# Swiglu experts of a four-layer block stack: activations read from the PSUM banks, clip on GpSimd, loops unrolled

**Profiler page.** How to read it: one execution, slowest core, us unless ns; L and a number is a source line. 1 busy time by engine, 2 the same in 40 slices (tenths; PEclk the granted TensorE clock), 3 DMA queues, 4 the chain that set the end, 5 groups by cost and what they waited for, 6 DMA issues and landing times. The chain is left out here.

```text
span 4504.5 us, 75021 instructions
## 1 busy us (share of the span) xinstructions
PE 3843.3 (85%) x30202; PEld 1360.5 (30%) x30202; DVE 3483.0 (77%) x3641; ACT 2700.7 (60%) x4915; POOL 442.0 (10%) x322
## 2 busy tenths in 40 slices
PE   5888886568888958799999999999699588888687
PEld 2222223222222332233333333333344222222333
DVE  5999992489999627698988988987411599999288
ACT  2999994139999922245444445445243199999355
POOL 1000000010000006000000000000012100000055
PEclk6999997769999978899999999999799699999898
DMA  2000000020000010000000000000020200000020
GB/s 63 2 5 5 2 5 4 28 49 2 5 5 5 2 38 25 1 6 6 11 6 6 11 6 6 11 6 11 14 83 21 51 2 5 5 2 5 15 74 28
DMA packets 54331, 71.23 MB, mean 16 GB/s; under 512 B 20176, under 2 KB 32096, under 8 KB 53344
## 3 DMA queue, kind: packets, MB, share of 16 engines
q1 hardware_dynamic: 54000, 66.58, 5.7%
HBM read 55.41 MB, written 8.00 MB: 14 GB/s over the span
## 5 line engine op out<-in xcount | busy, mean ns | idle before, releaser
L625 DVE TENSOR_REDUCE att_tile_max<-psum 128x2 f32<-128x1024 f32 x1536 | 1745.7, 1215 | 66.3 <-PE psum L487 66.1
L607 ACT ACTIVATE att_probs<-psum 128x512 f32<-128x512 f32 x3072 | 1630.5, 597 | 109.5 <-PE psum L499 72.9
L518 PE MATMUL psum<-att_probs,v_ext 128*32 128x256 f32 x12288 | 983.1, 392 | 29.2 <-ACT att_o_sb L592 29.2
L1096 ACT ACTIVATE att_probs<-psum,exp_scale 128x512 f32<-128x512 f32 x1024 | 619.6, 688 | 574.1 <-PE psum L993 574.1
L487 PE MATMUL psum<-k_all,q_all 24*128 24x512 f16 x3072 | 626.9, 405 | 211.1 <-DVE att_tile_max L625 185.3
L1115 DVE TENSOR_REDUCE att_tile_max<-psum 128x2 f32<-128x1024 f32 x512 | 627.1, 1225 | 187.5 <-PE psum L974 179.2
L499 PE MATMUL psum<-q_all,k_all 26*128 26x512 f16 x3072 | 675.2, 387 | 3.8
L1144 DVE TENSOR_TENSOR att_sums<-att_sums,att_probs 128x1024 f32<-128x1024 f32 x448 | 558.0, 1249 | 22.1 <-ACT att_probs L1096 22.1
L1010 PE MATMUL psum<-att_probs,att_v_all 128*64 128x512 f32 x2048 | 495.5, 605 | 0.0
L487 PEld LDWEIGHTS psum<-k_all,q_all 24*128 24x128 f16 x3072 | 145.7, 91 | 892.3 <-DVE att_tile_max L625 844.4
L518 PEld LDWEIGHTS psum<-att_probs,v_ext 128*32 128x32 f32 x12288 | 244.7, 108 | 380.4 <-issue 314.0
(11 more groups left out here) (328 smaller groups left out, 3218.9 us busy)
## 6 DMA issues: line engine op xcount, KB each, us to landing
moe_gate<-gates_dram SPq DMA_DIRECT2D x64, 256.0 KB, 3.2
att_inverse_all<-inv SPq DMA_DIRECT2D x64, 128.0 KB
moe_w<-in_l_w SPq DMA_DIRECT2D x24, 256.0 KB, 6.2
k_all<-k SPq DMA_DIRECT2D x36, 96.0 KB
q_all<-q SPq DMA_DIRECT2D x36, 96.0 KB
k<-proj_parts SPq DMA_DIRECT2D x12, 256.0 KB, 2.1
q<-proj_parts SPq DMA_DIRECT2D x12, 256.0 KB, 2.1
att_inverse_all<-inv SPq DMA_DIRECT2D x48, 64.0 KB
```

Of the source, the lines that this page charges most:

```text
L518: mm = nc.tensor.matmul(psum[32 * j:32 * j + 32, O_BANK, at], v_ext[:, kt, 4 * g + j, :], probs[:, 4 * (s % SLOTS) + j, at], start=kt == 0 ...
L607: nc.scalar.activation(probs[:, 4 * (s % SLOTS) + j, :], psum[:, bank(("score", s, j)), :], ACT.Exp, scale=float(8 ** -0.5) / HALF_SCALE * ...
L625: nc.vector.tensor_reduce(tile_max[:, (p // TT) % 2, j0:j0 + 2, i // CH, i % CH], psum[:, 2 * (n % 2):2 * (n % 2) + 2, :], AX.X, ALU.max). ...
L1096: nc.scalar.activation(probs[:, 4 * (s % SLOTS) + j, :], psum[:, bank(("score", s, j)), :], ACT.Exp, scale=exp_scale).then_inc(ring_taken, 1)
```

**Starting point.**

| | us |
|---|---|
| median of 3 runs | 4505.55 (4504.51 to 4508.1) |
| profiled execution, its own time | 4506.3 |
| profiled execution, span | 4504.5 |

**Computes.**

```python
def _swiglu(h):
    x_glu = jnp.minimum(h[..., ::2], LIMIT)            # LIMIT = 7.0
    x_lin = jnp.clip(h[..., 1::2], -LIMIT, LIMIT)
    return x_glu * jax.nn.sigmoid(ALPHA * x_glu) * (x_lin + 1.0)   # ALPHA = 1.702
...
def body(acc, ew):
    w1, b1, w2, b2, we = ew                            # 8 experts, hidden width 2 x 256
    h = _swiglu(t @ w1 + b1)
    y = h @ w2 + b2
    return (acc + we[:, None] * y, None)
...
return x + y
```

**Patch.** ScalarE takes the sigmoid straight from the gated bank (scale 1.702, bias 1.702 b1, prepared in `b_sig`) and copies the linear bank with the bias plus one (`b_lin`). VectorE forms (bank + b1) * sigmoid into `moe_glu`, without a limit; the limit stands in the last product as a minimum with 7 sigmoid(1.702 * 7). GpSimd clips the linear half between -6 and 8 into `moe_clipped`, and VectorE multiplies the two into `moe_hidden`. VectorE's and GpSimd's work is written as one unrolled sequence over all 32 chunk-experts, in which an expert's output is taken two experts later, also across chunks. The loops of the other engines are unrolled for this kind. The gelu kind keeps its code.

```diff
+GLU_TOP = GLU_LIMIT / (1.0 + float(np.exp(-GLU_ALPHA * GLU_LIMIT)))
...
         def over_chunks(eng, body):
             body(0)
-            with eng.Fori(1, CH) as c:
-                body(c)
+            if kind == "swiglu":
+                for c in range(1, CH):
+                    body(c)
+            else:
+                with eng.Fori(1, CH) as c:
+                    body(c)
...
 TensorE
-                            after(pe, raw_ready, c * NH + 2 * (k // 2 - 1))
+                            after(pe, lin_ready if i % 2 else glu_ready, c * NY + (k // 2 - 1))
...
 ScalarE
-                            after(act, prod_ready, c * NY + (k - 3))
-                            for i, dst in ((0, glu), (1, lin)):
-                                b = e * HB + 2 * i + j
-                                act.wait_ge(h_ready, c * NH + (2 * k + i + 1))
-                                nc.scalar.activation(dst[:, k % 4, :], psum[:, (2 * k + i) % 4, :], ACT.Identity,
-                                                     bias=b1[:, b:b + 1]).then_inc(raw_ready, 1)
-                            if k:
-                                gate_half(c, k - 1)
+                            b = e * HB + j
+                            act.wait_ge(h_ready, c * NH + (2 * k + 1))
+                            after(act, glu_ready, c * NY + (k - 3))
+                            nc.scalar.activation(sig[:, k % 4, :], psum[:, 2 * k % 4, :], ACT.Sigmoid,
+                                                 bias=b_sig[:, b:b + 1], scale=GLU_ALPHA).then_inc(sig_ready, 1)
+                            act.wait_ge(h_ready, c * NH + (2 * k + 2))
+                            after(act, clipped_ready, c * NY + (k - 3))
+                            nc.scalar.activation(lin[:, k % 4, :], psum[:, (2 * k + 1) % 4, :], ACT.Identity,
+                                                 bias=b_lin[:, b + 2:b + 3]).then_inc(lin_ready, 1)
...
 VectorE
+            if kind == "swiglu":
+                nc.vector.tensor_scalar(b_sig[:, :], b1[:, :], GLU_ALPHA, None, ALU.mult).then_inc(b_ready, 1)
+                nc.vector.tensor_scalar(b_lin[:, :], b1[:, :], 1.0, None, ALU.add).then_inc(b_ready, 1)
+
+            def glu_half(k):
+                b = k // 2 % E * HB + k % 2
+                dve.wait_ge(sig_ready, k + 1)
+                after(dve, h_done, k - 3)
+                nc.vector.scalar_tensor_tensor(glu[:, k % 4, :], psum[:, 2 * k % 4, :], b1[:, b:b + 1],
+                                               sig[:, k % 4, :], ALU.add, ALU.mult).then_inc(glu_ready, 1)
+
+            def product(k):
+                dve.wait_ge(clipped_ready, k + 1)
+                dve.wait_ge(glu_ready, k + 1)
+                after(dve, y_part, k - 3)
+                nc.vector.scalar_tensor_tensor(hidden[:, k % 4, :], glu[:, k % 4, :], GLU_TOP, clipped[:, k % 4, :],
+                                               ALU.min, ALU.mult).then_inc(h_done, 1)
...
+            if kind == "swiglu":
+                for n in range(CH * E + 2):
+                    if n < CH * E:
+                        for k in (2 * n, 2 * n + 1):
+                            glu_half(k)
+                            if k:
+                                product(k - 1)
+                    elif n == CH * E:
+                        product(CH * NY - 1)
+                    if n >= 2:
+                        take((n - 2) // E, (n - 2) % E)
+                    if n < CH * E and n % E == 1:
+                        start_total(n // E)
...
 GpSimd
+            def clip(k):
+                pool.wait_ge(lin_ready, k + 1)
+                after(pool, h_done, k - 3)
+                nc.gpsimd.tensor_scalar(clipped[:, k % 4, :], lin[:, k % 4, :], GLU_LIMIT + 1.0, 1.0 - GLU_LIMIT,
+                                        ALU.min, ALU.max).then_inc(clipped_ready, 1)
+
+            if kind == "swiglu":
+                for n in range(CH * E + 2):
+                    if n < CH * E:
+                        clip(2 * n)
+                        clip(2 * n + 1)
+                    if n >= 2:
+                        add_up((n - 2) // E, (n - 2) % E)
+                        if (n - 2) % E == E - 1:
+                            finish((n - 2) // E)
```

More of the change, by code:

```diff
@@ L23 @@
 ROW_UNIT = 2.0 ** 15
+GLU_LIMIT = 7.0
+GLU_ALPHA = 1.702
+GLU_TOP = GLU_LIMIT / (1.0 + float(np.exp(-GLU_ALPHA * GLU_LIMIT)))
 ROW_UNIT_PAIR = float(np.array([0x78007800], np.uint32).view(np.float32)[0])
@@ L1539, in experts @@
         extra = sb("extra", [P, CW])
+        b_sig = sb("b_sig", [P, E * HB])
+        b_lin = sb("b_lin", [P, E * HB])
+        sig = sb("sig", [P, 4, CW])
         glu = sb("glu", [P, 4, CW])
-        sig = sb("sig", [P, 4, CW])
         lin = sb("lin", [P, 4, CW])
-        prod = sb("prod", [P, 4, CW])
+        clipped = sb("clipped", [P, 4, CW])
         w_in = [sem(f"w_in{e}") for e in range(E)]
@@ L1548, in experts @@
         h_ready = sem("h_ready")
-        raw_ready = sem("raw_ready")
         h_done = sem("h_done")
@@ L1556, in experts @@
         x_ready = sem("x_ready")
+        b_ready = sem("b_ready")
+        sig_ready = sem("sig_ready")
         glu_ready = sem("glu_ready")
-        sig_ready = sem("sig_ready")
         lin_ready = sem("lin_ready")
-        prod_ready = sem("prod_ready")
+        clipped_ready = sem("clipped_ready")
         block = ctx.enter_context(nc.Block())
@@ L1615, in chunk @@
                         done = k + 1 if kind == "gelu" else k // 2 + 1
-                        if (kind == "gelu" or j >= 2) and (not isinstance(c, int) or done > OUT_LAG):
+                        if (kind == "gelu" or j >= 2) and (not isinstance(c, int) or c or done > OUT_LAG):
                             out(c, done - 1 - OUT_LAG)
@@ L1624, in _ @@
             act.wait_ge(b_in, 32)
[L1626 to L1630, removed]
+            if kind == "swiglu":
+                act.wait_ge(b_ready, 2)
             def chunk(c):
@@ L1645, in chunk @@
                             n = c * NY + k
-                            after(act, prod_ready, c * NY + (k - 3))
-                            for i, dst in ((0, glu), (1, lin)):
-                                b = e * HB + 2 * i + j
-                                act.wait_ge(h_ready, c * NH + (2 * k + i + 1))
-                                nc.scalar.activation(dst[:, k % 4, :], psum[:, (2 * k + i) % 4, :], ACT.Identity,
-                                                     bias=b1[:, b:b + 1]).then_inc(raw_ready, 1)
-                            if k:
-                                gate_half(c, k - 1)
-                if kind == "swiglu":
-                    gate_half(c, NY - 1)
+                            b = e * HB + j
[7 more added lines that the diff above has]
+                                                 bias=b_lin[:, b + 2:b + 3]).then_inc(lin_ready, 1)
             over_chunks(act, chunk)
@@ L1667, in take, with start_total, chunk @@
                                         ALU.mult).then_inc(y_taken, 1)
-            def chunk(c):
-                at = bass.ds(c * CW, CW)
+            def start_total(c):
                 dve.wait_ge(bias_ready, c + 1)
                 after(dve, total_step, c * E)
-                nc.vector.tensor_tensor(extra[:, :], psum[:, 6, :], residual[:, at],
+                nc.vector.tensor_tensor(extra[:, :], psum[:, 6, :], residual[:, bass.ds(c * CW, CW)],
                                         ALU.add).then_inc(extra_ready, 1)
+            def chunk(c):
+                start_total(c)
                 for e in range(E):
[L1676 to L1690, removed]
                     if e >= 2:
@@ L1694, in chunk @@
                 take(c, E - 1)
-            over_chunks(dve, chunk)
+            if kind == "swiglu":
[11 more added lines that the diff above has]
+                        start_total(n // E)
+            else:
+                over_chunks(dve, chunk)
         @block.gpsimd
@@ L1709, in add_up, with finish @@
                                             ALU.add).then_inc(total_step, 1)
[L1711 to L1724, removed]
+            def finish(c):
                 at = bass.ds(c * CW, CW)
@@ L1727, in chunk @@
                 nc.gpsimd.tensor_tensor(x[:, at], x[:, at], total[:, :], ALU.add).then_inc(x_ready, 1)
-            over_chunks(pool, chunk)
+            def chunk(c):
+                for e in range(E):
+                    add_up(c, e)
+                finish(c)
+            def clip(k):
[3 more added lines that the diff above has]
+                                        ALU.min, ALU.max).then_inc(clipped_ready, 1)
+            if kind == "swiglu":
+                for n in range(CH * E + 2):
[6 more added lines that the diff above has]
+                            finish((n - 2) // E)
+            else:
+                over_chunks(pool, chunk)
 def block_stack(nc, a, out):
```

**Outcome.** The kernel now needs 1.1% less time.

The changed kernel takes 4457.16 us (median of 4 runs, 4452.15 to 4460.42) against 4505.03 us: ratio 0.9892, 95% interval 0.9874 to 0.9909. The profiled execution has a span of 4458.5 us, 46.0 us less than before, and the same mean granted clock, 0.931.

A forecast was written before the change was run, and what follows sets the result against it. It took VectorE to bound the swiglu stage before and TensorE after: 392 records x 0.43 = 169 us from about 4279 us, some 7 us of tail, 4455 us, plus 3 us for waits and given as 4465 us, range 4456 to 4488.

The forecast's parts named there:

- TensorE sets the pace after the change: Swiglu stage: TensorE at 0.43 us a record, 2.58 us per pair, against VectorE's about 1.8 us.
- The stop at chunk ends goes: Swiglu chunk ends: the drain goes, since VectorE's and GpSimd's sequences run across chunks.
- VectorE's 0.69 us form: Swiglu pairs: VectorE has two passes at 0.69 us and half a weighted output, about 1.8 us per pair.
- The clip on GpSimd, the one price without a row: GpSimd's two-operation clip, unmeasured; if it costs the replaced product's 1.33 us, GpSimd needs 2.0 us per pair plus gaps.
- The feared case, over 3 us: GpSimd's clip over 3.0 us: an expert 7.4 us, 32 of them 237 us, ending near 4530 us; slower overall 0.04.
- The sum: Swiglu stage to span end: 392 records, 169 us from about 4279 us, plus some 7 us: 4455 us, 44 us less.
- a tail of 7 us: End of the span: last clip, product, output and sums, some 7 us after TensorE's records.
- The 3 us given back: Swiglu chunk starts: 3 us allowed for waits while a chunk's total is started, giving 4465 us.

**Why the prediction was right, and where its reasons were not.**

The forecast was 4465 us, faster, in a range from 4456 to 4488; the kernel takes 4457.16 us, against 4505.03 us, close to the fast end of the range.

**The main cause.** In the kernel before, VectorE's passes from SBUF and GpSimd's two-input passes (its product and its sums) kept each other waiting, and VectorE needed 6.36 us for an expert, where TensorE needs 5.15 us. With GpSimd's product left out and VectorE's three passes untouched, VectorE's clip fell from 1.49 to 0.43 us and the kernel took 4469.93 us, 0.68% less. The change ends the collision in another way. VectorE makes two passes per pair instead of three. One reads a PSUM bank, and GpSimd does not hold it up (0.75 us, also beside a sum of 1.26 us). The other starts ahead of GpSimd's next clip every time and takes 0.68 us. GpSimd's pass per pair is shorter, 0.92 us with one input instead of 1.33 us with two.

**TensorE sets the pace after the change: right.** The prediction took VectorE for the engine that held the experts back, with its clip at 1.49 us beside a busy GpSimd, and argued TensorE's pace from the 0.43 us a record in the gelu experts, where TensorE never stops. The changed kernel has the same 0.43 us, 96 records in 41.0 us with no gap; TensorE's waits for experts' outputs fell from 34.9 to 0.3 us.

**The stop at chunk ends goes: right, but it is the smaller part of the gain and not free-standing.** Before, TensorE waited about 5 us at the start of a chunk, because VectorE and GpSimd ended the chunk before with its last two outputs. In the order across chunks alone, with the old passes, the kernel gains 0.12% (4497.38 us): TensorE's waits for `moe_hidden` fall from 15.7 to 0.7 us, but those for VectorE's weighted outputs grow from 19.2 to 29.3 us. Once GpSimd's product is left out, the same order takes the time from a ratio of 0.9932 to 0.9893, 0.39%. That kernel, which computes less, ends 1.07% below the kernel before, and the changed one 1.08%: in both TensorE hardly waits any more (1.0 and 0.3 us). Unrolling the loops without changing the order gives nothing (0.9998).

**VectorE's 0.69 us form taken as a fixed price: wrong as a reason, right in the sum, by luck.** The prediction priced both new VectorE passes at 0.69 us, read from a pass with two SBUF inputs that mostly ran while GpSimd was still waiting for it; its longest case, 1.57 us, was a warning. With limit and clip written in that form, the clip took 1.76 us beside GpSimd and the kernel 4538.14 us, 0.77% slower. In the changed kernel the two passes do take 0.75 and 0.68 us, for reasons that the prediction didn't give: one reads a bank, and the other starts when GpSimd's sum is all but over and ahead of its next clip, which then waits.

**The clip on GpSimd, the one price without a row: too high.** It was taken as 1.33 us, the price of the old product; it is 0.92 us, and 0.62 us at best. The feared case, over 3 us, is far off.

**The sum.** From 392 records at 0.43 us and a tail of 7 us the last sum was to end at 4455 us; in the profile it ends at 4453.3 us (4452.08 and 1.26). TensorE's part ends 1 us later than the sum had it, at 4449.3 us, and the tail takes 4 us instead of 7. The 3 us given back for waits at the start of a chunk's total don't appear on TensorE. VectorE does wait there, 4.4 us in three times, but TensorE's second products run three pairs behind and wait 0.3 us in all. These 3 us and the shorter tail account for the distance between 4465 us and the profiled run, 4460.42 us; that this run is the slowest of the four makes up the rest to their median.

**What stays open.** In the changed kernel itself the share of the bank read and that of GpSimd's shorter pass were not run apart. Whether a one-input pass on GpSimd would hold up VectorE no run shows, since VectorE's pass from SBUF started ahead of the clip every time. The nearest run, in which one of the old three VectorE passes reads the bank while GpSimd keeps its product, and in the order across chunks, took 4468.62 us, ratio 0.9920, so three quarters of the gain (0.80% of 1.08%) come without the move of the clip to GpSimd and with VectorE still at three passes.

**What to carry to other kernels.**

A pass's mean time in a profile is a price at its place: look for its shortest case, and at what the other engine ran during the long ones, before moving it. Where VectorE and GpSimd work from SBUF at the same time, on whatever tiles, try a VectorE pass that reads an operand from PSUM (0.68% here), or take GpSimd's two-input pass away (0.68% too); rewriting the held pass in another SBUF form made it worse (0.77% slower). Take away the pace-setter first: an order without stops at chunk ends was worth 0.12% while VectorE was late and 0.39% afterwards.

**What the runs showed of the hardware.**

- A VectorE pass with SBUF inputs alone that starts well inside a GpSimd two-input pass ends a fixed time after it, however long that takes: 0.27 to 0.30 us for the tensor-scalar form (0.41 us alone), 0.54 to 0.56 us for the form with two tensors (0.68 us alone). A pass with one input in PSUM runs through: 0.74 to 0.75 us where it reads an expert's first products, inside GpSimd's sums or product. The Trainium skill states a conflict of this kind in "Advanced Engine Details and Errata", section "Miscellaneous Facts": GpSimd shares a read and a write interface with VectorE, in conflict with its two-port modes and with its instructions of two SBUF inputs. By that, the tensor of -7 as a second SBUF input could not help, and the trace agrees: 1.76 us.
- It works both ways: GpSimd's product of 1.26 us took 1.65 us behind VectorE's two-tensor pass, its clip 0.92 us behind VectorE's product instead of 0.62 us. Behind the weighted output, which reads a bank, the product kept its 1.26 us.
- On GpSimd a 128x512 4-byte pass with two inputs takes 1.26 us, with one input and two operations 0.62 us (once; 0.91 us or more in the other 63). The Trainium skill's "GPSIMD Engine Reference", section "Engine selection", calls GpSimd about twice as slow as VectorE for two inputs and roughly at line rate for one. For two inputs the trace agrees, with 0.68 us on VectorE; for one, VectorE's clip in the same form takes 0.41 us against GpSimd's 0.62 us.
